# Unread TensorE products at the front and in the last four rounds of a decoder layer

## The chip, the cores and the metric

The kernel runs on one core of one Trainium2 chip. The metric is the device time of one execution in microseconds (us). A NeuronCore has TensorE (PE in the profile, with its weight loads as PEld), VectorE (DVE), ScalarE (ACT), GpSimd (POOL), and SyncE (SP), which here issues the loads and stores. Each engine works through its own instructions in order and waits on semaphores for the others.

## The reference

One decoder layer on `x`, 4 batches of 256 tokens of 256 channels, in float32:

```python
x = layernorm(x + attn(x))        # 16 heads of 128: q, k rms-normed, ALiBi, causal softmax,
                                  # y = P v rms-normed, y @ Wproj
x = layernorm(x + xattn(x, ctx))  # 256x256 softmax of ctx queries and keys, applied to x
x = layernorm(x + ffn(x))         # sigmoid(q(x) q(Wg)^T) * (q(x) q(Wu)^T), then q(h) q(Wd)^T
```

`q` rounds activations to 8-bit steps per token and weights to -1, 0, 1 times a scale.

## The kernel before

**Front.** Tokens stand in 8 tiles of 128 (two per batch). SP loads `x` of batch 0, the first head's three weight pieces (`w_raw`), the other batches of `x`, the cross-attention weights and context, the second head's weights, and then the feed-forward weights and `Wproj`. POOL sets the constants first, each with a count on `s_const`: `ident`, `ones`, `minus_half`, `round_col` are counts 1 to 4, and the identity, its bf16 copy and two more memsets make 8. PE waits for 8, turns batch 0 of `x` (`turn_x(0)`, L410: four 128x128 transposes), ACT rounds the result to `xT_hi` (L661), DVE splits the first weights (L831, L833) and then takes the remainder `xT_lo` (L816).

**Attention.** 64 steps (16 heads by 4 batches), pipelined over steps, the first 16 unrolled. A step of PE is: `qkv(0)`, six products of 128x384 for the first token tile (L520; hi and lo parts by two halves of the channels), the transposes of the normed q and k of the step before (L533), `qkv(1)` for the second tile, and the scores and sums of earlier steps (L557 to L577). The normed q and k come by way of ACT squares (L700) and a copy of v (L704), DVE sums (L902), POOL's power (L327) and DVE's product (L896). In step 0 PE also turns the other batches: `turn_x(1)` stands between `qkv(0)` and `qkv(1)`, `turn_x(2)` and the cross-attention weights behind `qkv(1)`.

**Rounds.** Behind attention stand eleven rounds, `m` from -1 to 9, each with work on three token tiles at once: projection and first layer norm of tile `m + 1`, cross-attention and the gate and up products of tile `m`, and the down product of tile `m - 2`. On PE a round is, in this order: transposes of the quantised hidden row `hq` (L609), `fill(0)`, the down product from `hT`, ACT's copy of these transposes (L616, eight products of 128x256), `fill(1)`, transposes of `x1` (L625), `fill(2)`, transposes of `xq` (L632), the cross-attention product (L639), gate and up (L650, eight products of 128x512), `fill(3)`. `fill(i)` issues some of the projections that are left (L460); by the end of round 5 none is left. Rounds 6 to 9 are so without fill, round 7 has no `x1` part, and rounds 8 and 9 have only the transposes of `hq` and the down product. On DVE the down product's result is added at L1012, followed by the moments, `down_scale` (L1016) and `hq` (L1019), which waits for ACT's rounded row (L798).

Of the kernel before, what the change touches and what calls it, by code (L numbers as in the profile page):

```python
# [34 lines left out]
P = 128  # L35
# [3 lines left out]
BANK = 512  # L39


def decoder_kernel(nc, x, ctx_in, wq, wk, wv, wproj, q_rms, k_rms, subln, xwq, xbq, xwk, xbk,
# [16 lines left out]
    CROSS_STEP = 9  # L59
    QUANT_STEP = 10  # L60
    UNROLLED = 16
    FF_STEP = 5
    SPLITS = 3
    VW = D + 1
# [2 lines left out]
    assert D == P and CC == P and T == 2 * P and C == 2 * P and B == 4 and H % 2 == 0  # L67
    assert TRIPS == FC and FF_STEP + 3 == PAIR

    ctx = ExitStack()  # L70
    with ctx:
        def sb(name, shape, dt=F32):
            return ctx.enter_context(nc.sbuf_tensor(name, shape, dt))

        def sem(name):
            return ctx.enter_context(nc.semaphore(name))
# [12 lines left out]
        ident16 = sb("ident16", [P, P], BF16)  # L89
        ones = sb("ones", [P, P])  # L90
# [30 lines left out]
        wgT = sb("wgT", [P, KC, F], BF16)  # L121
# [34 lines left out]
        ps = ctx.enter_context(nc.psum_tensor("ps", [P, 8, BANK], F32))  # L156
# [12 lines left out]
        s_const, s_split_hi, s_split, s_split_dve, s_bias, s_vecs = (sem(n) for n in (  # L169
            "constants_set", "w_hi_split", "w_lo_split", "w_first_split_by_vector", "bias_set", "vecs_scaled"))  # L170
# [35 lines left out]
        def wait(eng, semaphore, count):  # L206

            if not isinstance(count, int) or count > 0:
                eng.wait_ge(semaphore, count)

        def attention_steps(eng, step, depth):

            for n in range(UNROLLED):
                step(n, n // B, n % PAIR, lambda k, n=n: n >= k, n // PAIR)
            with eng.Fori(UNROLLED // PAIR, TRIPS) as trip:
                for j in range(PAIR):
# [4 lines left out]
        def ff_unit(n, j, trip):  # L223

            if isinstance(n, int):
                return ((n - QUANT_STEP) % 3, (n - QUANT_STEP) // 3) if QUANT_STEP <= n < UNROLLED else None
            return (j - FF_STEP, trip) if j >= FF_STEP else None

# [3 lines left out]
        @block.sync  # L232
        def _(sp):
            def load_w(h, r):
                for a in range(3):
                    sp.dma_start(w_raw[:, r, :, a, :], w_d[a][:, :, bass.ds(h * D, D)]).then_inc(s_wraw[r], 16)

            def load_ff(i):
                w = (w_gate, w_up, w_down)[i]
                sp.dma_start(ff_raw[:, i].rearrange("p (k c) -> p k c", c=w.shape[1]),  # L240
                             w.rearrange("(k p) c -> p k c", p=P)).then_inc(s_ff[i], 16)

            def load_x(n, first, last):
                tiles = slice(TT * first, TT * last)
                sp.dma_start(x_sb[:, tiles, :], x_d[:, tiles, :]).then_inc(s_x[n], 16)

            load_x(0, 0, 1)
            load_w(0, 0)
            load_x(1, 1, B)
            sp.dma_start(xw_sb[:, 0, :], xwq).then_inc(s_xw, 16)  # L250
            sp.dma_start(xw_sb[:, 1, :], xwk).then_inc(s_xw, 16)
            sp.dma_start(ctx_sb, ctx_in.rearrange("b (t p) c -> p (b t) c", p=P)).then_inc(s_ctx, 16)
            load_w(1, 1)
            load_ff(0)
            load_ff(1)
            load_ff(2)
            sp.dma_start(wp[:], wproj.rearrange("(h p) c -> p h c", p=P)).then_inc(s_wp, 16)
            sp.wait_ge(s_split_dve, 2)

            with sp.Fori(1, TRIPS) as trip:  # L260
                for r in range(2):
                    sp.wait_ge(s_split, trip * (2 * SPLITS) + SPLITS * (r - 1))
                    load_w(trip * 2 + r, r)
            for u in range(NT):
                sp.wait_ge(s_ln[2], u + 1)
                sp.dma_start(out_d[u], fin[:, u % 2]).then_inc(s_out[u % 2], 16)
            for slot in range(2):
                sp.wait_ge(s_out[slot], 16 * NT // 2)
# [128 lines left out]

        @block.tensor
        def _(pe):
            pe.wait_ge(s_const, 8)  # L400

            def turn_x(b):

                bank = (6, 5, 7, 6)[b]
                pe.wait_ge(s_x[min(b, 1)], 16)
                if b == 3:
                    pe.wait_ge(s_xlo, 1)
                for k in range(KC):
                    for t in range(TT):
                        last = pe.transpose(ps[:, bank, k * T + t * P:k * T + (t + 1) * P],  # L410
                                            x_sb[:, b * TT + t, k * P:(k + 1) * P], ident[:])
                last.then_inc(s_xT, 1)
# [24 lines left out]
            def energies(b):  # L437
# [5 lines left out]
                                     kcT[:, b * T:(b + 1) * T], start=True, stop=True)  # L443
                last.then_inc(s_en, 1)

            turn_x(0)

            def project(u, heads):

# [50 lines left out]
            def step(n, head, j, live, trip):  # L500
                b, r = j % B, j // B
                first = n if isinstance(n, int) else UNROLLED

# [93 lines left out]
            for m in range(-1, NT + 2):  # L597
                u = m - 2

                def fill(i):  # L600
                    for _ in range(min(fills.get(m, (3, 4, 3, 6))[i], len(later))):
                        tile, head = later.pop(0)
                        project(tile, [head])

                if u >= 0:
                    pe.wait_ge(s_sig, min(2 * m - 1, 2 * NT))
                    pe.wait_ge(s_hq, u + 1)
                    for f in range(FC):
                        last = pe.transpose(turned_h[:, f * P:(f + 1) * P], hq[:, f * P:(f + 1) * P], ident16[:])  # L609
                    last.then_inc(s_th, 1)  # L610
                fill(0)
                if u >= 0:
                    pe.wait_ge(s_hT, u + 1)
                    wait(pe, s_mv[2], u)
                    for f in range(FC):
                        last = pe.matmul(ps[:, 3, 0:C], hT[:, f, :], wdT[:, f, :], start=(f == 0), stop=(f == FC - 1))  # L616
                    last.then_inc(s_dn, 1)
                fill(1)
                if m + 1 < NT:
                    pe.wait_ge(s_ln[0], m + 2)  # L620
                    wait(pe, s_sig, 2 * m - 1)
                    if m < 0:
                        pe.wait_ge(s_yT, STEPS)
                    for k in range(KC):
                        last = pe.transpose(ps[:, 4, k * P:(k + 1) * P], x1[:, k * P:(k + 1) * P], ident[:])  # L625
                    last.then_inc(s_t1, 1)
                fill(2)
                if 0 <= m < NT:
                    pe.wait_ge(s_xq, m + 1)
                    wait(pe, s_sig, 2 * m)  # L630
                    for k in range(KC):
                        last = pe.transpose(turned_x[:, k * P:(k + 1) * P], xq[:, k * P:(k + 1) * P], ident16[:])  # L632
                    last.then_inc(s_tq, 1)
                if m + 1 < NT:
                    b = (m + 1) // TT
                    pe.wait_ge(s_x1T, m + 2)
                    wait(pe, s_mv[1], m + 1)
                    for k in range(KC):
                        last = pe.matmul(ps[:, 2, 0:T], x1T[:, k, :], attn[:, b * TT + k, :],  # L639
                                         start=(k == 0), stop=(k == KC - 1))  # L640
                    last.then_inc(s_xm, 1)
                if 0 <= m < NT:
                    pe.wait_ge(s_xqT, m + 1)
                    pe.wait_ge(s_wtc, 3 * FC)
                    for i, (w, done) in enumerate(((wgT, s_gate), (wuT, s_up))):
                        for f in range(2):
                            if i == 1:
                                wait(pe, s_hid, 2 * (m - 1) + f + 1)
                            for k in range(KC):
                                last = pe.matmul(ps[:, 4 + 2 * i + f, :], xqT[:, k, :], w[:, k, f * BANK:(f + 1) * BANK],  # L650
                                                 start=(k == 0), stop=(k == KC - 1))
                            last.then_inc(done, 1)
                fill(3)
# [4 lines left out]
        def _(act):  # L658
# [34 lines left out]
            def step(n, head, j, live, trip):  # L693
                first = n if isinstance(n, int) else UNROLLED

# [108 lines left out]
        def _(dve):  # L804
# [82 lines left out]
            def step(n, head, j, live, trip):  # L887
                first = n if isinstance(n, int) else UNROLLED

# [151 lines left out]
```

## Time and profile before

| | |
|---|---|
| time, median of 3 runs | 432.8 us (432.24 to 433.91) |
| profiled execution: its time, its span | 433.64 us, 431.8 us |
| busy share of the span | PE 92%, PEld 84%, DVE 73%, ACT 61%, POOL 53% |
| chain that ended last, shares | PE 71%, issue 5%, POOL 5%, DVE 4% |
| mean granted clock of PE | 0.984 of full |
| last three of 40 slices, PE busy and PE clock in tenths | 5 4 2 and 9 8 5 |

The span is the part of the profiled execution that the trace covers; 1.84 us of that execution lie outside it. The granted clock is given as a share of full speed, 2.4 GHz; 0.50 is the lower level, 1.2 GHz. It is recorded from its changes, and no change is recorded in the first microseconds, where the durations of equal products have to tell the level. Times of a matmul go from its start to the end of its last column's way through the array, so that matmuls in a stream overlap: the pace of a stream is read from start to start.

### The profile page before, as it was taken

The page shows a single profiled execution, that of the slowest core. Times are in us where ns is not written, and L with a number is a line of the kernel's source. Part 1 is how long each engine was busy: PE and PEld are TensorE (multiplying, and loading weights), DVE is VectorE, ACT ScalarE, POOL GpSimd, SP SyncE. Part 2 cuts the span into 40 slices and gives each one's busy share as a digit, 9 for nine tenths or more (in the row PEclk, how much of TensorE's full clock was granted, in tenths as well). Part 3 has the DMA queues.
Part 4 walks back from the last instruction along what each step waited for, and adds up shares of the span by engine and source line. Part 5 has one row for each costly group of instructions (what it writes and reads, how often), then busy time and mean ns, then how long its engine had stood idle before and what let it go on. Part 6 is the DMA issues. An engine that isn't in the chain of part 4 may idle for free.

```text
span 431.8 us, 9621 instructions
## 1 busy us (share of the span) xinstructions
PE 398.6 (92%) x2606; PEld 362.4 (84%) x2612; DVE 317.0 (73%) x973; ACT 261.4 (61%) x766; POOL 227.0 (53%) x396
## 2 busy tenths in 40 slices
PE   2899979999999999999999999999999899999542
PEld 2889979989999999999999999999998678777321
DVE  1567978987797788779779878877932477667782
ACT  1458867767677677676766767767633244444550
POOL 4354645566676666766667666665411223332423
PEclk9999999999999999999999999999999999999985
DMA  6980100010101101011010110000000000000000
GB/s 198 354 238 2 38 0 17 24 37 2 39 1 38 36 0 36 0 36 36 0 36 0 36 34 2 0 0 0 0 0 2 1 2 14 12 14 12 4 23 24
DMA packets 21751, 14.57 MB, mean 34 GB/s; under 512 B 1760, under 2 KB 21472, under 8 KB 21728
## 3 DMA queue, kind: packets, MB, share of 16 engines
q1 hardware_dynamic: 21008, 14.29, 11.0%
q8 instruction: 11, 0.18, 0.2%
q10 hardware_dynamic: 720, 0.00, 0.1%
q14 instruction: 12, 0.10, 0.1%
HBM read 13.24 MB, written 1.05 MB: 33 GB/s over the span
## 4 chain that ended last, share of the span: by engine, by line
PE 71%; issue 5%; POOL 5%; DVE 4%; ACT 1%; POOLq 0%; DVEq 0%
PE ps L520 23%; PE ps L460 12%; PE ps L533 5%; PE ps L558 5%; PE ps L541 4%; PE ps L566 3%; PE ps L577 3%; PE ps L568 3%; PE ps L567 3%; PE ps L557 3%; PE ps L650 2%; POOL qk_rstd L327 2%; PE ps L616 2%; PE ps L639 2%; POOL y_rstd L322 1%
## 5 line engine op out<-in xcount | busy, mean ns | idle before, releaser
L327 POOL TENSOR_TENSOR qk_rstd<-qk_sum,minus_half 128x2 f32<-128x2 f32 x128 | 88.3, 690 | 99.0 <-DVE qk_sum L902 97.4
L520 PE MATMUL ps<-w_hi,xT_hi 128*128 128x384 f32 x256 | 99.4, 388 | 4.0 <-DVE xT_lo L816 4.0
L520 PE MATMUL ps<-w_hi,xT_lo 128*128 128x384 f32 x256 | 87.2, 341 | 0.0
L520 PE MATMUL ps<-w_lo,xT_hi 128*128 128x384 f32 x256 | 87.1, 340 | 0.0
L902 DVE TENSOR_REDUCE qk_sum<-sq 128x2 f32<-128x258 f32 x128 | 53.6, 419 | 35.2 <-ACT sq L700 33.4
L700 ACT ACTIVATE sq<-ps 128x256 f32<-128x256 f32 x128 | 48.9, 382 | 41.9 <-PE ps L520 41.6
L896 DVE TENSOR_TENSOR qk_n<-ps,qk_rstd 128x256 f32<-128x256 f32 x128 | 54.1, 423 | 17.5 <-POOL qk_rstd L327 16.6
L322 POOL TENSOR_TENSOR y_rstd<-y_sum,minus_half 128x2 f32<-128x2 f32 x64 | 48.5, 757 | 25.1 <-DVE y_sum L909 20.9
L460 PE MATMUL ps<-wp,yT 128*128 128x256 f32 x256 | 60.1, 380 | 0.0
L754 ACT ACTIVATE sqy<-ps 128x258 f32<-128x258 f32 x64 | 24.8, 388 | 56.3 <-PE ps L568 56.3
L520 PEld LDWEIGHTS ps<-w_hi,xT_hi 128*128 128x128 f32 x256 | 48.9, 191 | 5.5 <-POOL w_lo L293 4.4
L460 PEld LDWEIGHTS ps<-wp,yT 128*128 128x128 f32 x256 | 47.0, 190 | 6.1
L520 PEld LDWEIGHTS ps<-w_lo,xT_hi 128*128 128x128 f32 x256 | 49.2, 192 | 1.1 <-issue 1.0
L520 PEld LDWEIGHTS ps<-w_hi,xT_lo 128*128 128x128 f32 x256 | 48.6, 190 | 0.0
L949 DVE CUSTOM_DVE_ANT_0 score<-ps,bias 128x128 f32<-128x128 f32 (+1 forms) x128 | 40.3, 352 | 2.8 <-PE ps L558 2.8
L533 PE MATMUL ps<-ident,qk_n 128*128 128x128 f32 x256 | 38.8, 274 | 1.9 <-DVE qk_n L896 1.4
L373 POOL TENSOR_SCALAR var_eps<-mean_var 128x1 f32<-128x1 f32 x24 | 5.6, 233 | 64.8 <-DVE mean_var L963 64.7
L558 PE MATMUL ps<-kT,qT 128*128 128x256 f32 x128 | 38.2, 380 | 0.0
L928 DVE COPY pT<-ps 128x384 f32<-128x384 f32 x64 | 35.0, 547 | 2.5 <-PE ps L541 2.5
L533 PEld LDWEIGHTS ps<-ident,qk_n 128*128 128x128 f32 x256 | 31.0, 140 | 6.6 <-issue 4.9
L293 POOL TENSOR_TENSOR w_lo<-w_raw,w_hi 128x256 fp32r<-128x256 f32 x46 | 34.1, 741 | 3.9
L704 ACT COPY v_sb<-ps 128x128 f32<-128x128 f32 x128 | 34.0, 266 | 0.0
(130 smaller groups left out, 855.4 us busy)
## 6 DMA issues: line engine op xcount, KB each, us to landing
w_raw<-in_L_attn_Wq SPq DMA_DIRECT2D x16, 128.0 KB, 2.2
w_raw<-in_L_attn_Wk SPq DMA_DIRECT2D x16, 128.0 KB, 2.2
w_raw<-in_L_attn_Wv SPq DMA_DIRECT2D x16, 128.0 KB, 2.3
wp<-in_L_attn_Wproj SPq DMA_DIRECT2D x1, 2048.0 KB, 14.6
ff_raw<-in_L_ffn_w_gate SPq DMA_DIRECT2D x1, 1024.0 KB, 7.0
ff_raw<-in_L_ffn_w_up SPq DMA_DIRECT2D x1, 1024.0 KB, 9.5
ff_raw<-in_L_ffn_w_down SPq DMA_DIRECT2D x1, 1024.0 KB, 10.4
out<-fin SPq DMA_DIRECT2D x8, 128.0 KB, 1.7
```

The costliest lines, as they stand in the source:

```text
L293: pool.tensor_tensor(lo, raw, hi, ALU.subtract).then_inc(s_split, by)
L322: pool.tensor_tensor(y_rstd[:], y_sum[:], minus_half[:], ALU.pow).then_inc(s_ry, 1)
L327: pool.tensor_tensor(qk_rstd[:, t, :], qk_sum[:, t, :], minus_half[:], ALU.pow).then_inc(s_rs[t], 1)
L460: last = pe.matmul(ps[:, u % 2, 0:C], yT[:, h * B + b, t * P:(t + 1) * P], wp[:, h, :], start=(h == 0), stop=(h == H - 1))
L520: last = pe.matmul(ps[:, t, 0:3 * D], xa[:, k, tok], wa[:, r, k * 3 * D:(k + 1) * 3 * D], start=(i == 0), stop=(i == len(parts) - 1))
L533: last = pe.transpose(dst[:, t * P:(t + 1) * P], qk_n[:, t, a, :], ident[:])
L558: pe.matmul(ps_s[:, S1], qT[:, P:T], kT[:], start=True, stop=True).then_inc(s_s, 1)
L700: act.activation(sq[:, t, :, 0:D], ps[:, t, 0:2 * D].rearrange("p (a d) -> p a d", a=2), ACT.Square).then_inc(s_sq[t], 1)
L896: dve.tensor_tensor(qk_n[:, t], ps[:, t, 0:2 * D].rearrange("p (a d) -> p a d", a=2), r, ALU.mult).then_inc(s_qkn[t], 1)
L902: dve.tensor_reduce(qk_sum[:, t, :], sq[:, t], AX.X, ALU.add).then_inc(s_ss[t], 1)
L928: dve.tensor_copy(pT[:], ps_pT).then_inc(s_pT, 1)
L949: last = dve.tensor_tensor_reduce(score[:, s], ps_s[:, s], bias[:, r, s], 1.0, 3e38, ALU.add, ALU.min, neg_max[:, t:t + 1])
```

## The change

Before the wait for all eight constants, PE waits for four and issues six products of `ones` with `ones` (128x128, float32) into PSUM bank 7; behind `turn_x(0)` it issues four more. In rounds 6 to 9 each `fill` issues bf16 products of the identity with the first 512 columns of the gate weights into PSUM bank 0, 12, 12, 12 and 4 in a round, and there is a fifth place for them, `fill(4)`, between the cross-attention product and gate and up. Nothing reads these results.

```diff
+    WARM_FRONT = (6, 4)
+    WARM_BACK = {6: (4, 2, 1, 5, 0), 7: (4, 3, 2, 2, 1), 8: (4, 4, 0, 4, 0), 9: (4, 0, 0, 0, 0)}
...
         @block.tensor
         def _(pe):
+            pe.wait_ge(s_const, 4)
+            for _ in range(WARM_FRONT[0]):
+                pe.matmul(ps[:, 7, 0:P], ones[:], ones[:], start=True, stop=True)
             pe.wait_ge(s_const, 8)
...
+            def keep_running(count, bank):
+
+                for _ in range(count):
+                    pe.matmul(ps[:, bank, 0:P], ones[:], ones[:], start=True, stop=True)
+
             turn_x(0)
+            keep_running(WARM_FRONT[1], 7)
...
                 def fill(i):
+                    for _ in range(WARM_BACK.get(m, (0,) * 5)[i]):
+                        pe.matmul(ps[:, 0, :], ident16[:], wgT[:, 0, 0:BANK], start=True, stop=True)
+                    if i == 4:
+                        return
                     for _ in range(min(fills.get(m, (3, 4, 3, 6))[i], len(later))):
                         tile, head = later.pop(0)
                         project(tile, [head])
...
+                fill(4)
                 if 0 <= m < NT:
                     pe.wait_ge(s_xqT, m + 1)
```

## Rows read from the trace of the kernel before

**Rows 1.** Stretches: busy us of each engine (instructions), granted PE clock, DMA share, GB/s.
```profile
18.00:400.00 382.00, 376.53 (x2493) 347.10 (x2496) 291.72 (x912) 243.48 (x738) 209.48 (x349) 1.00 0.08 25
406.50:417.80 11.30, 4.45 (x34) 2.43 (x34) 9.31 (x24) 5.96 (x9) 4.67 (x11) 1.00 0.04 13
418.00:431.80 13.80, 4.78 (x24) 2.83 (x24) 4.42 (x11) 2.71 (x3) 3.65 (x9) 0.50 0.08 29
```
**Rows 2.** Timeline of PE, front: start us, us, instruction, idle before and releaser.
```profile
4.12 1.09 PE L410 MATMUL ps<-ident,x_sb 128*128 128x128 f32 x4 [4.12 <-DMA x_sb<-in_x]
9.25 0.66 PE L520 MATMUL ps<-w_hi,xT_hi 128*128 128x384 f32 x1 [4.04 <-DVE xT_lo L816]
...
11.30 1.06 PE L410 MATMUL ps<-ident,x_sb 128*128 128x128 f32 x4
12.01 0.67 PE L520 MATMUL ps<-w_hi,xT_hi 128*128 128x384 f32 x1
...
14.08 1.05 PE L410 MATMUL ps<-ident,x_sb 128*128 128x128 f32 x4
...
17.82 0.63 PE L533 MATMUL ps<-ident,qk_n 128*128 128x128 f32 x4 [1.37 <-DVE qk_n L896]
18.29 0.60 PE L410 MATMUL ps<-ident,x_sb 128*128 128x128 f32 x4
18.73 0.60 PE L424 MATMUL ps<-ident,yT 128*128 128x128 f32 x4
19.08 0.42 PE L520 MATMUL ps<-w_hi,xT_hi 128*128 128x384 f32 x1
...
20.21 0.38 PE L557 MATMUL ps<-kT,qT 128*128 128x128 f32 x2
20.43 0.60 PE L558 MATMUL ps<-kT,qT 128*128 128x256 f32 x2
```
**Rows 3.** Timeline of POOL, ACT and DVE, front.
```profile
1.04 0.10 POOL L276 MEMSET round_col<- 128x1 f32 x1
...
5.24 0.58 ACT L661 CAST xT_hi<-ps 128x512 fp32r<-128x512 f32 x1 [0.83 <-PE ps L410]
...
8.47 0.68 DVE L816 TENSOR_TENSOR xT_lo<-ps,xT_hi 128x512 fp32r<-128x512 f32 x1
...
14.59 0.26 ACT L704 COPY v_sb<-ps 128x128 f32<-128x128 f32 x1
...
15.79 0.69 DVE L816 TENSOR_TENSOR xT_lo<-ps,xT_hi 128x512 fp32r<-128x512 f32 x1 [0.64 <-ACT xT_hi L661]
...
17.25 0.42 DVE L896 TENSOR_TENSOR qk_n<-ps,qk_rstd 128x256 f32<-128x256 f32 x1
```
**Rows 4.** DMA issued at 2.77 us: KB each, us to landing.
```profile
x_sb<-in_x SPq DMA_DIRECT2D x1, 768.0 KB, 6.8
```
**Rows 5.** DMA issued at 8.37 us, the last weight piece of the second head.
```profile
w_raw<-in_L_attn_Wv SPq DMA_DIRECT2D x1, 128.0 KB, 4.7
```
**Rows 6.** Timeline of PE, rounds 7 to 9.
```profile
409.63 1.05 PE L616 MATMUL ps<-wdT,hT 128*128 128x256 bf16 x8 [1.10 <-ACT hT L777]
...
414.03 1.03 PE L650 MATMUL ps<-wuT,xqT 128*128 128x512 bf16 x4
416.80 0.61 PE L609 MATMUL ps<-ident,hq 128*128 128x128 bf16 x8 [1.74 <-DVE hq L1019]
418.51 1.89 PE L616 MATMUL ps<-wdT,hT 128*128 128x256 bf16 x8 [1.10 <-ACT hT L777]
422.45 1.01 PE L609 MATMUL ps<-ident,hq 128*128 128x128 bf16 x8 [2.05 <-DVE hq L1019]
```
**Rows 7.** Timeline of ACT and DVE, round 8.
```profile
419.64 1.24 ACT L798 ACTIVATE ff_raw<-ff_raw,round_col,h_inv 128x1024 f32<-128x1024 f32 x1 [1.19 <-DVE h_inv L968]
420.44 0.49 DVE L1012 SCALAR_TENSOR_TENSOR res<-ps,down_scale,x 128x256 f32<-128x256 f32 x1 [0.83 <-PE ps L616]
...
421.62 0.68 DVE L1019 TENSOR_SCALAR hq<-ff_raw 128x1024 bf16<-128x1024 f32 x1
```

## The prediction

> **What bounds the kernel now.** I read the page first (shares of the engines, PE's clock by slices), then the windows for the long middle and the end, then the timelines of both ends. In the middle PE is the bound: from 18 to 400 us it is busy 376.53 of 382 us at a clock of 1.00 [rows 1]. What starts the middle earlier ends it earlier, as long as no load is late. At both ends PE is not the bound, but its own instructions lie on the chain, and there some of them run at half clock.
>
> At the front the reader sees it in equal work at two paces [rows 2]. The six products of `qkv(0)` take from 9.25 to 11.30, 2.05 us; the same six take from 19.08 to 20.21, 1.13 us. Four transposes take from 11.30 to 12.01, 0.71 us, and later from 18.29 to 18.73, 0.44 us. So PE begins at 1.2 GHz and is at 2.4 GHz by 19 us. At the end it is told outright: 1.00 between 406.5 and 417.8, where PE is busy 4.45 of 11.30 us, and 0.50 from 418 on [rows 1]; the down product of eight takes 1.05 us before the fall and 1.89 us behind it [rows 6].
>
> **The change part by part.** It removes nothing. Its gain, if there is one, is a higher clock under instructions that stand on the path; its cost is whatever the new products delay.
>
> *Front, cost.* `round_col`, the fourth constant, is set at 1.14 us [rows 3], so the six products can start there. One 128x128 float32 product costs 0.22 us at full clock (20.21 to 20.43, in two records) [rows 2]. At half clock no such product is shown; by the ratio of the two groups above, 2.05 to 1.13, it is 0.40 us, and by the ratio of the two clocks 0.44 us. I take 0.44: six are 2.6 us and end by 3.8, ahead of the transposes at 4.12, which wait for `x`. The four behind the transposes' start-to-start 0.85 us end by 4.12 + 0.85 + 1.76 = 6.7, and PE has nothing before 9.25 [rows 2]. Should PE be unable to start early (no row shows it at work before 4.12), the six would push the transposes by at most 2.6 us. Their result `xT_hi` is ready at 5.82 and is read at 8.47 [rows 3], a cover of 2.65 us. The cost is 0 at the one end and about 0 at the other; without the cover it would be 2.6.
>
> *Front, gain, if PE is at full clock from 9.25 on.* Its start stays at 9.25, since the weights' loads and their splits set it. Then `qkv(0)` ends its issue at 10.38, `turn_x(1)` at 10.82 and `qkv(1)` at 11.95; `turn_x(2)` follows with its 0.60 us and is done at 12.55, where it was done at 15.13 [rows 2]: 2.58 us earlier. ACT must first square tile 1 and copy its v, which ended 14.85, 0.77 us behind `turn_x(2)`'s start at 14.08 [rows 2, 3]; so it is free at 12.72, and DVE's third remainder, 15.79 before, comes 0.17 us less early than PE allows, by 2.4. Behind it stand the scaled vectors and the normed tile 1 at 17.25, for which PE's transposes at 17.82 wait with 1.37 us of idle [rows 2, 3]; all of that is DVE's own order and moves with it. Loads could take the place of PE: the other batches of `x` land at 2.77 + 6.8 = 9.6, before `turn_x(1)` at 10.4 [rows 4], and the second head's weights at 8.37 + 4.7 = 13.1 [rows 5], before POOL's split at about 13.9 (it stood at 15.9 behind the second power, which comes 2 us earlier). I take 2.4 us, passed on whole by the bound middle. With a clock that rises later than 9.25 the gain is a part of it, down to 0.
>
> *Back, cost.* At full clock four products of 128x512 take 1.03 us from first start to last end [rows 6]. `fill(0)`'s four stand in the wait for `hT`, 1.10 us in each of the four rounds: hidden. `fill(1)`'s and `fill(3)`'s eight of round 8 are at most 2.1 us in a wait of 2.05 us, which itself grows by 0.1 as shown below; since the drain is counted in both, they are hidden too. `fill(3)` of round 7, two products, has 1.74 us. The rest is smaller against its wait. DVE, ACT and POOL read nothing of it. Cost 0 at full clock; at half clock they don't fit (third rival).
>
> *Back, gain, if the clock stays at 1.00.* The down product of round 8 ends at 418.51 + 1.05 = 419.56 instead of 420.40. DVE then adds it at about 419.63 rather than 420.44, 0.81 us earlier, and could begin `hq` at 420.81. But `hq` needs ACT's rounded row, 419.64 + 1.24 = 420.88 [rows 7]: it begins at 420.91, so ACT is late next and 0.71 us is kept of 0.81. The last transposes of `hq` take 0.61 instead of 1.01 us, 0.40 us; the last down product has the same form and 0.84 us as the first [rows 6]. Sum 0.71 + 0.40 + 0.84 = 1.95 us.
>
> *A rule against the front.* The only PE work between the six and the four is transposes, and in round 8 eight transposes at 416.80 did not keep the clock from falling about a microsecond later [rows 1, 6]. The Trainium skill (TensorE: Matmul & The Clock Gate, Part 4: PE-mode transpose) says that a transpose does not count as work for the clock gate as a product does. By that rule the front has a hole of about 0.9 us in its activity, and the sum may lose its first term, 431.7 us, which is the far end of the first rival below; without it, it is 429.3. The trace fits the rule but has no transposes alone for longer.
>
> **Sum.** 433.64, the profiled execution, minus 2.4 minus 1.95 is 429.3 us. The three runs' median, 432.8, lies 0.84 below the profiled time, so a typical execution pays less at half clock than this one; what is left when nothing is paid should be the same for both, so I count from the profiled one.
>
> **Rivals.**
>
> 1. *The front stays at half clock for some or all of its work* (the products come too early or too thinly, or PE falls back in the wait between 6.7 and 9.25). For it: from 9.25 to 14.08 PE worked without a gap and was slow all that time [rows 2], so the rise comes well behind the work that brings it; and ahead of 9.25 stand 2.5 us without any work. Against: six products, the transposes and four products are 5.5 us of nearly unbroken work that starts 8 us ahead of 9.25. Time: between 433.64 - 1.95 = 431.7 and 429.3, most likely 430.2 to 431.7. The three runs of the kernel before lie 1.67 us apart, which a rise at different points of the front could make. The Trainium skill (TensorE: Matmul & The Clock Gate, Part 1) says that the moment does not start from the kernel's start and differs between executions; with that rule each run would draw its own time in this rival's range.
>
> 2. *The products lift nothing*, neither end moves: 432.8 (433.6 by the profiled one). Against it: the kernel's own products did lift the clock before 19 us [rows 2], and these are products of the same form and about the same length.
>
> 3. *The clock falls in the last rounds all the same, and the unread products are then in the way* (slower). Place: round 8 behind the down product. Price: the ratio 1.89 to 1.05 makes eight products 8 x 0.22 x 1.8 = 3.2 us instead of 1.75. They start behind the last start of the slow down product, about 420.2, and end at 423.4, where `hq`'s transposes stood at 422.45: 0.95 us late. The four of round 9 take 1.6 us in a wait of 1.10, of which about 0.2 us of drain comes off: 0.4 more. If the fall already catches round 8's `fill(0)`, 0.4 again. That is 1.4 to 1.8 us: 435.0 to 435.5 without the front's gain, 432.6 to 433.1 with it. It decides from the first product that runs at 0.50 ahead of round 9. Against it: ahead of the fall PE was busy 4.45 us from 406.5 to 417.8 [rows 1]; five products of round 6, twelve of round 7 and four of round 8 add 21 x 0.22 = 4.6 us there, and no wait is left as idle as it was.
>
> **How the numbers follow.** Forecast 0.56: 429.3, its own range 428.4 to 430.2 (0.8 us for a typical run below the profiled one, the rest for the partly risen front). Rival 1 0.30, rival 2 0.06, rival 3 0.08. The range for eight in ten is 428.3 to 431.9: it takes in the forecast and nearly all of rival 1. A measurement of this kernel tells 0.5%, 2.2 us, from no change: faster is below 430.6. Forecast 0.55 and a quarter of rival 1, 0.07, make 0.62 faster; slower, above 435.0, is rival 3 without the front, 0.05; the rest, 0.33, is the same.
>
> **What would show it.** Right at the front: `qkv(0)` at 9.25 takes 1.1 us, and the transposes of q and k start near 15.4. Wrong: 2 us again, or a load as the releaser ahead of `turn_x(1)`. Right at the back: granted clock 1.00 to the last down product, both of them near 1.05 us, `hq` of round 8 released by ACT. Wrong: 0.50 in the last stretch, or PE as the engine that is late ahead of L609 or L616 in rounds 6 to 9. The prediction is wrong altogether if the middle's start moves and its end doesn't.

## The result, and the profile after

| kernel | executions | median us (lowest to highest) | ratio to the kernel before (95% interval) |
|---|---|---|---|
| before | 20 | 433.27 (431.60 to 435.28) | |
| the change | 20 | 432.15 (430.25 to 434.21) | 0.9971 (0.9959 to 0.9984) |

1.1 us faster where 4.3 us off the profiled execution, 3.5 off the first median, were forecast; the time lies outside the range. The profiled execution is one of the quickest of the twenty: 430.29 us, span 428.3, mean granted clock 0.993. The span of all twenty goes from 428.3 to 431.9 us and their mean clock from 0.994 to 0.985, so that this trace shows what the change can do and not what it does as a rule.

The stretches of the kernel after (busy us of PE, PEld, DVE, ACT, POOL with instructions, granted clock, DMA share, GB/s), to be held beside [rows 1]; line numbers shift with the edit, so that L520 of before is L531 here:

```profile
5.90:9.25 3.35, 0.58 (x5) 0.39 (x4) 1.79 (x3) 0.00 (x0) 1.54 (x2) 1.00 1.06 328
9.25:12.70 3.45, 3.37 (x12) 3.31 (x13) 0.42 (x1) 0.76 (x3) 0.16 (x1) 0.51 1.18 301
12.70:18.00 5.30, 4.47 (x32) 4.00 (x31) 3.64 (x10) 3.09 (x10) 3.06 (x5) 1.00 1.09 350
18.00:400.00 382.00, 376.62 (x2494) 346.40 (x2493) 292.72 (x916) 243.60 (x737) 209.61 (x350) 1.00 0.08 25
...
417.00:424.00 7.00, 5.29 (x36) 2.94 (x36) 3.82 (x10) 2.25 (x2) 1.90 (x4) 1.00 0.11 37
```

The end is as forecast: full clock until the last product is done. The front is not. Here a fall of the clock is recorded, and there must have been a rise ahead of it: PE was at 1.00, had 0.58 us of work in the 3.35 us from 5.9 on, and is at 0.51 just when the first real products start. The timeline of PE at the front says the same in durations, beside [rows 2]:

```profile
1.20 2.93 PE L404 MATMUL ps<-ones 128*128 128x128 f32 x12 [1.20 <-POOL round_col L278]
4.14 1.09 PE L415 MATMUL ps<-ident,x_sb 128*128 128x128 f32 x4
5.02 1.46 PE L454 MATMUL ps<-ones 128*128 128x128 f32 x8
9.33 0.66 PE L531 MATMUL ps<-w_hi,xT_hi 128*128 128x384 f32 x1 [2.85 <-DVE xT_lo L832]
...
11.38 1.06 PE L415 MATMUL ps<-ident,x_sb 128*128 128x128 f32 x4
12.09 0.67 PE L531 MATMUL ps<-w_hi,xT_hi 128*128 128x384 f32 x1
12.56 0.40 PE L531 MATMUL ps<-w_lo,xT_hi 128*128 128x384 f32 x1
...
16.39 0.63 PE L544 MATMUL ps<-ident,qk_n 128*128 128x128 f32 x4 [0.82 <-DVE qk_n L912]
```

`qkv(0)` takes from 9.33 to 11.38, 2.05 us, as before. The pace changes at 12.6, and the middle starts at 16.39 instead of 17.82. The change's own cost is next to nothing: the six end at 4.13 (the forecast was 3.8), the transposes start at 4.14 for 4.12, and the wait ahead of 9.33 is still 2.85 us long.

The end of PE and the rows beside it, to be held beside [rows 6, 7]:

```profile
415.30 0.61 PE L624 MATMUL ps<-ident,hq 128*128 128x128 bf16 x8 [1.31 <-DVE hq L1035]
415.75 1.03 PE L613 MATMUL ps<-wgT,ident 128*128 128x512 bf16 x4
417.01 1.05 PE L631 MATMUL ps<-wdT,hT 128*128 128x256 bf16 x8 [0.24 <-ACT hT L793]
417.90 1.89 PE L613 MATMUL ps<-wgT,ident 128*128 128x512 bf16 x8
420.27 0.61 PE L624 MATMUL ps<-ident,hq 128*128 128x128 bf16 x8 [0.48 <-DVE hq L1035]
...
421.98 1.05 PE L631 MATMUL ps<-wdT,hT 128*128 128x256 bf16 x8 [0.24 <-ACT hT L793]
```
```profile
418.15 1.24 ACT L814 ACTIVATE ff_raw<-ff_raw,round_col,h_inv 128x1024 f32<-128x1024 f32 x1 [1.19 <-DVE h_inv L984]
...
419.43 0.69 DVE L1035 TENSOR_SCALAR hq<-ff_raw 128x1024 bf16<-128x1024 f32 x1
```

Taken as differences to before, the eight transposes of round 8 are 1.50 us earlier (415.30 for 416.80), those of round 9 2.18 (420.27 for 422.45), the last down product starts 2.58 earlier (421.98 for 424.56) and the span ends 3.5 earlier. So in these two executions the front gave 1.43, the middle 0.07, the way to `hq` 0.68, the transposes 0.40 and the last product with its tail 0.9. Every fill fits: the wait for `hT` shrinks from 1.10 to 0.24 us, and the eight products of round 8 leave 0.48 of the wait for `hq`. DVE's `hq` starts 0.04 us behind the end of ACT's row, as forecast.

The 1.43 compares two draws. From the start of `qkv(0)` to the transposes of q and k it takes 8.57 us in the profile before, but 7.99, 7.11 and 6.96 in the three later profiles without products at the front (e2, e9, e7 below), because the clock rises at another point in each. With the ten products it takes 7.06 to 7.52 in five profiles (the change, e1, e4, e6, e11), so a part of the 1.43 is the slow draw of the profile before.

The twenty executions fall into three levels of mean clock: 0.993 to 0.994 (six, median 430.5 us, the profiled one among them), 0.989 to 0.990 (eight, 432.2 us) and 0.985 (six, 433.4 us). The section on e9 to e11 takes up what sets them apart.

### The profile page after: what moved, and what is told of

It reads as the page before. It is cut to its first block, busy times and chain, and to the rows that moved or that the text cites. A ratio compares the mean times of both kernels' runs of the same rounds, so it can differ in the third digit from the quotient of the medians.

```text
span 428.3 us, 9747 instructions
## 1 busy us (share of the span) xinstructions
PE 408.7 (95%) x2672; PEld 368.1 (86%) x2672; DVE 316.7 (74%) x973; ACT 261.3 (61%) x766; POOL 226.9 (53%) x396
## 4 chain that ended last, share of the span: by engine, by line
PE 70%; issue 6%; POOL 5%; DVE 4%; ACT 1%; POOLq 0%; DVEq 0%
PE ps L531 24%; PE ps L471 12%; PE ps L544 5%; PE ps L569 5%; PE ps L552 4%; PE ps L577 3%; PE ps L588 3%; PE ps L579 3%; PE ps L578 3%; PE ps L568 3%; PE ps L666 2%; POOL qk_rstd L329 2%; PE ps L654 2%; PE ps L631 1%; POOL y_rstd L324 1%
## 5 line engine op out<-in xcount | busy, mean ns | idle before, releaser
L531 PE MATMUL ps<-w_hi,xT_hi 128*128 128x384 f32 x256 | 99.3, 388 | 2.8 <-DVE xT_lo L832 2.8
L531 PE MATMUL ps<-w_hi,xT_lo 128*128 128x384 f32 x256 | 86.9, 340 | 0.0
L531 PE MATMUL ps<-w_lo,xT_hi 128*128 128x384 f32 x256 | 86.9, 339 | 0.0
L531 PEld LDWEIGHTS ps<-w_hi,xT_hi 128*128 128x128 f32 x256 | 48.8, 191 | 4.2 <-POOL w_lo L295 3.0
L531 PEld LDWEIGHTS ps<-w_lo,xT_hi 128*128 128x128 f32 x256 | 49.1, 192 | 1.1 <-issue 1.0
L531 PEld LDWEIGHTS ps<-w_hi,xT_lo 128*128 128x128 f32 x256 | 48.4, 189 | 0.0
```

The lines of the kernel that those rows point to most:

```text
L531: last = pe.matmul(ps[:, t, 0:3 * D], xa[:, k, tok], wa[:, r, k * 3 * D:(k + 1) * 3 * D], start=(i == 0), stop=(i == len(parts) - 1))
```

## The experiments

Each was timed together with the kernel before. Ratios are to it. Clock is the lowest and highest mean granted clock of an execution.

| run | front | 60 us | 335 us | rounds 6-9 | median us (lowest to highest) | ratio (95%) | clock |
|---|---|---|---|---|---|---|---|
| e1 | 6, 4 | | | | 433.97 (431.68 to 435.91) | 0.9996 (0.9976 to 1.0016) | 0.966 to 0.980 |
| e2 | | | | yes | 430.85 (430.68 to 432.61) | 0.9927 (0.9906 to 0.9949) | 0.993 to 0.998 |
| e3 | 6, 5, 4 | | | yes | 430.65 (429.15 to 432.17) | 0.9925 (0.9895 to 0.9954) | 0.988 to 0.997 |
| e4, the change | 6, 4 | | | yes | 431.59 (429.99 to 433.67) | 0.9954 (0.9935 to 0.9973) | 0.985 to 0.994 |
| e5 | 6, 6, 4, 2 | 8 | | yes | 429.31 (428.73 to 430.75) | 0.9912 (0.9881 to 0.9943) | 0.993 to 0.997 |
| e6 | 6, 4 | 8 | | yes | 430.88 (428.99 to 432.64) | 0.9936 (0.9915 to 0.9958) | 0.988 to 0.996 |
| e7 | | 8 | | yes | 431.26 (429.90 to 433.80) | 0.9956 (0.9935 to 0.9977) | 0.993 to 0.998 |
| e8 | 6, 6, 4, 2 | 8 | | | 431.87 (430.22 to 433.74) | 0.9960 (0.9940 to 0.9981) | 0.973 to 0.984 |
| e9 | | 8 | | | 433.21 (431.15 to 434.20) | 0.9996 (0.9981 to 1.0011) | 0.973 to 0.984 |
| e10, as e5 | 6, 6, 4, 2 | 8 | | yes | 430.46 (429.04 to 430.92) | 0.9930 (0.9909 to 0.9950) | 0.993 to 0.997 |
| e11, the change | 6, 4 | | | yes | 431.46 (430.22 to 433.91) | 0.9968 (0.9948 to 0.9989) | 0.985 to 0.994 |
| e12 | 6, 6, 4, 2 | 8 | 8 | yes | 429.26 (428.95 to 429.63) | 0.9899 (0.9878 to 0.9921) | 0.996 to 0.999 |

In the kernel before the mean clock went from 0.973 to 0.984 (the 63 executions timed beside e5, e9 and e12). The record begins with the first change, so that half speed ahead of a first rise is not in these means: kernels with and without products at the front can't be compared by them. Four groups shared their runs of the kernel before: e1 to e4, e5 to e8, e9 to e11, and e12. Each group ran on a chip of its own, so medians are compared within a group and ratios across groups.

**e1, the front's part alone**

```diff
-    WARM_BACK = {6: (4, 2, 1, 5, 0), 7: (4, 3, 2, 2, 1), 8: (4, 4, 0, 4, 0), 9: (4, 0, 0, 0, 0)}
+    WARM_BACK = {}
```

> Only the ten products at the front; rounds 6 to 9 as before. Theory 1 (the front's products lift the clock, and the idle wait from 6.5 to 9.3 us lets it fall again before the first real product): nothing gained, within 0.3 us of the kernel before on the median, the fall at the end as before (granted clock 0.50 from about 418 on), and in the profile qkv(0) at 9.3 us again about 2 us long. Rival 2 (the 1.4 us by which the middle starts earlier in the profile of the changed kernel come from the products): about 1.4 us faster on the median, the transposes of q and k near 16.4 us.

0.9996: nothing, as theory 1 has it. But its profile did not bear out the detail that `qkv(0)` is slow from its start. In this execution the fall comes later, inside `qkv(0)` (PE):

```profile
9.77 0.33 PE L531 MATMUL ps<-w_hi,xT_hi 128*128 128x384 f32 x1
9.94 0.47 PE L531 MATMUL ps<-w_lo,xT_hi 128*128 128x384 f32 x1
10.21 0.53 PE L531 MATMUL ps<-w_hi,xT_lo 128*128 128x384 f32 x1
```

Four products at 0.17 us a piece, then 0.32. The ten products lifted the clock, it stayed up for 0.8 us of `qkv(0)`, and `turn_x(1)` and all of `qkv(1)` ran slow. The fall, which e3 shows to come from the wait, is here when the kernel's own work is already running. The end missed its expectation too: the clock is at 0.50 from about 412.8 us on, not from 418, which costs part of gate and up of round 7 and the transposes of round 8 as well.

**e2, the rounds' part alone**

```diff
-    WARM_FRONT = (6, 4)
+    WARM_FRONT = (0, 0)
```

> Only the forty products in rounds 6 to 9; the front as before. Theory 1: all of the change's gain, ratio to the kernel before as that of the whole change (0.997, some 1.1 us), at most 0.9955 (1.95 us) if every execution of the kernel before pays in full at the end. Rival 2: at least 0.5 us slower than the whole change. Either: granted clock 1.00 until the last down product has ended, both last down products 1.05 us.

0.9927, at least all of the change's gain, and more than theory 1's cap of 0.9955, which the interval, up to 0.9949, leaves out. The cap took the fall of the profile before for every execution's; e8 shows below that the last rounds can pay more than 1.95 us. e7, the same but for the middle, has 0.9956 on twelve executions, and this one has six, so that luck in the sample may be a part of it. The profiled execution, the slowest of the six, showed something that no theory had. The clock fell in the middle of the kernel (windows, same columns as above, then PE's timeline):

```profile
61.00:63.00 2.00, 0.12 (x2) 0.00 (x0) 1.77 (x6) 0.65 (x3) 1.11 (x2) 1.00 0.00 0
63.00:66.40 3.40, 3.06 (x12) 3.10 (x13) 0.92 (x3) 0.61 (x2) 0.00 (x0) 0.50 0.03 5
```
```profile
63.34 1.08 PE L495 MATMUL ps<-ident,yT 128*128 128x128 f32 x4 [2.21 <-DVE w_inv L875]
64.07 0.67 PE L531 MATMUL ps<-w_hi,xT_hi 128*128 128x384 f32 x1
```

The same place in e4's profile, with the same wait and no fall:

```profile
61.85 0.63 PE L495 MATMUL ps<-ident,yT 128*128 128x128 f32 x4 [2.22 <-DVE w_inv L875]
62.23 0.42 PE L531 MATMUL ps<-w_hi,xT_hi 128*128 128x384 f32 x1
```

From the transposes of q and k in step 1 to those of `hq` in round 8 the middle takes 400.22 us here (17.55 to 417.77), 398.98 before and 398.91 in the change's profile: 1.24 us for one fall.

**e3, the front held**

```diff
-    WARM_FRONT = (6, 4)
+    WARM_FRONT = (6, 5, 4)
...
             keep_running(WARM_FRONT[1], 7)
+            pe.wait_ge(s_wraw[0], 48)
+            keep_running(WARM_FRONT[2], 7)
```

> The whole change with five instead of four products behind the first transposes, and four more that PE issues as soon as the first head's weights are loaded (about 7.4 us), so that the wait ahead of qkv(0) is filled in two pieces. Theory 1: the clock is up and stays up, qkv(0) at 9.3 us takes 1.1 us, the transposes of q and k start near 15.4 us, and the time is 1.0 to 2.4 us below that of the change, 430.0 or less on the median, with less spread. Rival 2: same as the change, within 0.4 us. Rival 3 (only many microseconds of the kernel's own products lift the clock): same or up to 0.3 us slower.

The mechanism of theory 1 was borne out in the profile: the clock stayed at 1.00, `qkv(0)` took 1.11 us (9.71 to 10.82), and the transposes of q and k start at 15.30, though `qkv(0)` started 0.46 us later than before (PE):

```profile
9.71 0.41 PE L533 MATMUL ps<-w_hi,xT_hi 128*128 128x384 f32 x1 [0.75 <-DVE xT_lo L834]
...
10.82 0.60 PE L415 MATMUL ps<-ident,x_sb 128*128 128x128 f32 x4
...
15.30 0.63 PE L546 MATMUL ps<-ident,qk_n 128*128 128x128 f32 x4 [0.72 <-DVE qk_n L914]
```

The size was not: 430.65 on six executions, 0.9 below e4, with intervals that overlap and still 3.0 us from the lowest to the highest, against a forecast of 430.0 or less. The profiled execution again had a fall near 61 us (middle 400.17 us), which is 1.2 us of what was missing.

**e4, the change again**

> The change itself, unaltered, timed beside the others. All theories: 0.997 of the kernel before. Its profile is a second look at the front and at the end: by theory 1 the clock is at half speed at 9.3 us again, and the place of the rise between 12 and 15.5 us sets the start of the middle (16.4 to 17.8 us); by rival 2 the rise is at 12.7 us again.

0.9954, against 0.9971 in the first measurement: overlapping intervals. Its profile shows the clock rising ahead of `qkv(0)`, falling at 9.7 and back at 13.1, so theory 1's statement that it is low at 9.3 and that the middle starts at 16.4 to 17.8 is again too narrow (16.06 here), and rival 2's 12.7 is wrong too. What is common to the change's profiles is a fall between 9.2 and 10.8 and a return behind `qkv(1)`'s start.

**e5 to e8, every wait filled, and each part taken off**

The waits that PE's list of waits names between 18 and 400 us are few; these are its first rows in the kernel after (waits in total, times, longest):

```profile
PE ps L495 <- DVE w_inv L875: 2.2, 1, 2.2
PE ps L640 <- ACT x L797: 2.1, 1, 2.1
```

The first is the wait of e2 and e3; it gets eight products into columns 384 to 511 of the scores' bank, which nothing else uses. At the front two products more go behind the transposes, and the wait ahead of `qkv(0)` is filled in two pieces, behind the loading of the first weights and behind their split:

```diff
-    WARM_FRONT = (6, 4)
+    WARM_FRONT = (6, 6, 4, 2)
...
             keep_running(WARM_FRONT[1], 7)
+            pe.wait_ge(s_wraw[0], 48)
+            keep_running(WARM_FRONT[2], 7)
+            pe.wait_ge(s_split_dve, 2)
+            keep_running(WARM_FRONT[3], 7)
...
+                if first == CROSS_STEP:
+                    for _ in range(8):
+                        pe.matmul(ps[:, 3, 3 * P:4 * P], ones[:], ones[:], start=True, stop=True)
                 if CROSS_STEP <= first < CROSS_STEP + B:
                     turn_cross(first - CROSS_STEP)
```

e5 has both. e6 has `WARM_FRONT = (6, 4)` as the change, e7 `(0, 0)`, and e8 is e5 with `WARM_BACK = {}`.

> The change's products in rounds 6 to 9; at the front six, then six behind the first transposes, four once the first weights are loaded and two once they are split; and in step 9 of attention eight unread float32 products into unused columns of the scores' bank, in PE's wait of 2.2 us for the weight scales near 60 us, where the clock of two profiled runs (back only, front held) fell for 3.4 us. Theory A (three idle places each let the clock fall, at different points in different executions): no execution below mean clock 0.996, spans near the 427.2 to 427.6 us of the best runs of the held front, median 429.0 to 429.6 us, a spread of under 1 us. Rival (the products of e3 already bring what can be had, the 1.1 us in the middle have another cause than the clock): median 430.3 to 431, spread as in e3.

> The change with the eight products in step 9 and nothing else. Theory A: the change's time without the 1.1 to 1.2 us that a part of its executions pay in the middle: 0.3 to 0.6 us below it on the median (some 431.2 us); the front unheld, so 1.2 to 2.0 us above the version with all held. Rival: the same as the change.

> As the run before, without any product at the front. Theory 1 (the change's front products are lost in the wait before 9.3 us): within 0.4 us of the change with the middle held. Rival 2 (they bring about 1.4 us): 1.0 to 1.5 us slower than that.

> Front and middle held as in the first of these runs, rounds 6 to 9 without unread products. The difference to the first is what the last four rounds' products are worth: 1.95 us by the prediction's sum where the fall comes at round 8's down product, up to 3 us if other executions fall earlier; mean clock near 0.98.

e5 came to 429.31 us, but one of five executions had a clock of 0.993 and a span of 428.9, which theory A excluded. By the medians of these four: the change's front products are worth 0.4 us (e7 minus e6; theory 1's bound was 0.4, rival 2's least 1.0, though the intervals overlap), the further ones 1.6 (e6 minus e5, within the expected 1.2 to 2.0), the rounds' products 2.6 (e8 minus e5, between the expected 1.95 and 3). PE's front in e5, to be held beside [rows 2]:

```profile
7.31 1.97 PE L454 MATMUL ps<-ones 128*128 128x128 f32 x12 [1.05 <-DMA w_raw<-in_L_attn_Wv]
9.22 0.41 PE L535 MATMUL ps<-w_hi,xT_hi 128*128 128x384 f32 x1
...
10.36 0.60 PE L415 MATMUL ps<-ident,x_sb 128*128 128x128 f32 x4
...
14.83 0.63 PE L548 MATMUL ps<-ident,qk_n 128*128 128x128 f32 x4 [0.72 <-DVE qk_n L919]
```

From the start of `qkv(0)` to the transposes of q and k are 5.61 us, where 8.57 were in the profile before: 2.96 us. The four other profiles of a held front have 5.59 to 5.62 (e3, e8, e10, e12). e7's profile, without any front product, has 6.96 (9.15 to 16.11): that execution's clock rose early by itself, which is why single profiles of the front mislead.

Why the rounds' products are worth more than 1.95 us in e8's comparison its profile shows: without them the clock fell not once but three times, at about 400, 410.5 and 421 us, and gate and up of rounds 6 and 7 paid too. e9's profile, with the same last rounds, has three falls as well. PE's rows in e8 (compare 1.03 for four such products in [rows 6]):

```profile
402.46 1.65 PE L673 MATMUL ps<-wgT,xqT 128*128 128x512 bf16 x4
403.95 1.03 PE L673 MATMUL ps<-wuT,xqT 128*128 128x512 bf16 x4
...
411.34 1.89 PE L673 MATMUL ps<-wgT,xqT 128*128 128x512 bf16 x4 [0.47 <-ACT xqT L816]
```

**e9 to e11**

e9 is the kernel before with the eight products at 60 us alone, e10 is e5 once more, e11 the change once more.

> Only the eight products in step 9 of attention; front and last rounds as before. Theory A (in a part of the executions the clock falls in PE's wait near 60 us): 0.3 to 0.7 us below the kernel before on the median, and granted clock 1.00 from 58 to 70 us in the profile. Rival: no difference, within 0.2 us.

> The version with front, middle and last rounds held once more, beside the change on the same chip. Theory A: 429.0 to 429.6 us on the median, 2 us or more below the change, ratio to the kernel before 0.990 to 0.992. Rival (its five first executions happened to be good ones): over 430.3 us.

> The change, unaltered, as the measure for the run before: 431.2 to 432.3 us on the median by every theory. In its profile, by theory 1, the clock is at half speed for some microseconds behind 9.3 us.

e9 missed: 0.9996, no gain to be measured, though its profile has 1.00 through the wait. How often the clock falls there in the kernel before is not shown; a fall in few executions, at 1.24 us each, would not be seen under a front and an end that vary by more. e11 came to 431.46 us, as expected, and its profile has the clock low from 10.7 to 14.1 us. e10 missed too: 430.46 us, and four of its six executions had clocks of 0.993 and 0.994. Its profile shows the second of the waits named above, in round 0 (windows, then PE's timeline):

```profile
336.90:340.40 3.50, 3.50 (x12) 2.69 (x11) 0.29 (x1) 0.89 (x3) 0.00 (x0) 0.52 0.00 0
```
```profile
336.61 0.54 PE L647 MATMUL ps<-ident,x 128*128 128x128 f32 x2 [2.06 <-ACT x L804]
336.94 2.77 PE L475 MATMUL ps<-wp,yT 128*128 128x256 f32 x6
```

In e5's profile the same wait brought no fall, and the six projection records take 1.46 us there instead of 2.77. The middle took 400.68 us in e10 and 398.97 in e5: 1.7 us for this fall. The mean clock of the profiled execution is 0.993 with it and 0.997 without, in the same kernel.

That difference, 0.004, is also about what sets the change's levels apart, and the times of its levels lie 1.7 and 1.2 us apart, much as these falls cost. Read so, 17 of its 44 executions (the result, e4, e11) have no fall but the front's, 15 have one more and 12 have two. Levels were read here, not traces: all three profiles of the change are of the highest level. Without products at the front, executions a level below their kernel's highest are rare: one in six in e2 and one in twelve in e7, where e6, with the ten products and the same wait open, has five in twelve (0.988 to 0.990). So the ten products seem to bring more falls in the middle, which would take back part of what they give; why they should was not tried.

**e12, the fourth place**

```diff
                 fill(1)
+                if m == 0:
+                    for _ in range(8):
+                        pe.matmul(ps[:, 3, 3 * P:4 * P], ones[:], ones[:], start=True, stop=True)
                 if m + 1 < NT:
```

> The version with all held and, in round 0, eight more unread float32 products in PE's wait of 2.06 us ahead of the transposes of x1 near 335 us, where the clock of its second profile fell from 336.9 to 340.3 us. Theory A (four idle places, each lets the clock fall in some executions): no execution under mean clock 0.996, spans 426.8 to 427.7 us, median 428.8 to 429.5 us with a spread of under 1 us. Rival (the executions at 428.5 to 429.0 us have another cause): mean clocks of 0.993 and spans of 428.5 us and more in about half of the executions again.

As theory A has it, but for one span 0.1 us above its bound: clocks of 0.996 to 0.999, spans of 427.1 to 427.8 us, 429.26 us with 0.7 us between the lowest and the highest of six, where six of e10 have 1.9 and twenty of the kernel before and of the change 3.7 and 4.0. Six are few: e5 and e10, the same but for this place, had five executions of eleven at 0.993 or 0.994, and at that rate six without one would come up about once in 40 times. The stretches of its profile:

```profile
9.00:18.00 9.00, 8.12 (x54) 7.43 (x55) 5.22 (x13) 4.86 (x14) 3.66 (x6) 1.00 1.12 330
58.00:70.00 12.00, 11.57 (x88) 11.12 (x86) 9.07 (x31) 7.03 (x23) 5.96 (x10) 1.00 0.00 1
332.00:345.00 13.00, 12.72 (x70) 10.44 (x68) 7.15 (x22) 3.69 (x8) 4.14 (x12) 1.00 0.00 1
400.00:424.00 24.00, 17.86 (x108) 9.04 (x108) 17.16 (x41) 11.37 (x15) 7.59 (x17) 1.00 0.05 17
```

It has the lowest ratio, 0.9899 of the kernel before; e5's median is as low (429.31) and its interval overlaps. It beats the change: its highest time is below the change's lowest in each of the three measurements, and its interval (0.9878 to 0.9921) lies below all three of the change's.

## Why the prediction was wrong

*Front, gain: the step that failed.* The sum took 2.4 us "if PE is at full clock from 9.25 on". It is not. The rise itself was forecast rightly (the four products behind the transposes take 1.46 us in the change's profile and 1.75 in e4's, where the rise comes later in them, and in e11's they take 1.92 and the rise comes behind them), but the wait that follows, 2.4 to 2.9 us in the profiles of the change, lets the clock fall again, at 9.3, 9.7 or 10.7 us, and it is back only after 12.7 to 14.1. e3 and e5, with that wait filled, have no fall there. This was the first rival, with 0.30 and a time of 430.2 to 431.7; it should have been the forecast, and it was even a little too quick, because in many executions more is lost in the middle. e1 (0.9996) and e7 minus e6 (0.4 us) show the front's ten products to be worth little, and e6 minus e5 (1.6 us) what holding the clock adds. The row that should have warned was in front of me: at the end the clock fell after a stretch in which PE was not idle but busy 4.45 of 11.30 us [rows 1], and the front's wait was emptier than that.

*The same step, its size.* Held, the front gives 2.96 us against the profile before, not 2.4. Part of the difference is DVE's small product of the scaled vectors, which I moved unaltered: it took 0.68 us beside POOL's `w_lo` before and 0.36 in e5, where it runs ahead of `w_lo`. That is 0.32 of the 0.56. The profile before has the slowest front of the four without front products; against the others the held front gives 1.3 to 2.4 us.

*What the prediction did not see.* Two waits of PE in the middle, 2.2 us near 60 and 2.06 near 335, let the clock fall in some executions. The prediction had a bound middle that passes the front's gain on whole, at 1.00 throughout [rows 1], which is true of the one profiled execution. Of the 2.85 us between the forecast and the median, 1.0 is in the change's profiled execution (430.29 us), where the front gave 1.43 for 2.4. The other 1.9 us lie between that execution and the median, in the levels with one and two falls more. That these are falls in the middle is not shown by a profile of the change itself; it rests on the levels and on e2, e3 and e10, whose code is the same there.

So the absolute level, counted down from the profiled execution, fits a kernel that pays nowhere (e12: 429.26, the forecast 429.3) and not a median of the change, which pays at the front each time (none of its 44 executions is above 0.994) and in the middle often. That the two figures agree so closely is partly luck, as the held front gives 0.56 us more than the sum had.

*Back, cost and gain: right.* All fills hidden at full clock, in every profile. Terms 0.71, 0.40 and 0.84 against 0.68, 0.40 and 0.84 in the trace. On the median it depends on what last rounds without these products pay, 2.6 us by e5 and e8, since in other executions the clock falls earlier than 418 us (e1, e8 and e9). The change as a whole gained only 1.1 to 2.2 us in its three measurements, rather less than this part by itself. The falls in the middle, commoner with the ten products than without, are a cause that the levels point to and no run isolates; e2 is 0.7 us quicker than e4, e7 0.4 us slower than e6, all within their intervals.

*Rival 3* (a fall all the same) did not come: 1.00 up to the last product in all profiles with the rounds' products.

*The rule on transposes.* The Trainium skill (TensorE: Matmul & The Clock Gate, Part 4: PE-mode transpose) says that a transpose does not count as work for the clock gate as a product does. By that rule the prediction feared to lose the rise in the hole between the six and the four. The rise came in each of the profiles with front products, so the hole did not prevent it; no run has transposes alone.

*The moment of the change.* With the first product at 1.20 us in each, the falls at the front come at 9.3, 9.7, 10.0 and 10.7 us, and in the wait near 60 us the clock falls in some profiles and not in others. The Trainium skill (TensorE: Matmul & The Clock Gate, Part 1) says that the moment differs between executions and does not start from the kernel's start; these runs agree.

## What to carry to other kernels

A clock that was lifted has to be kept until the work that needs it; fill the last wait ahead of that work first, behind a semaphore that shows how far the wait has run, and price the filling for both clocks. Where the clock depends on idle waits, one profile shows one draw: list PE's waits wherever they stand (2.06 and 2.2 us did it here) and look at the spread of the times, which was 3.7 us in the kernel before, 1.9 with three places filled (e10) and 0.7 with the fourth. Parts of such a change are told apart with the other draws held still, as in e5 to e8; e9, with front and end left to vary, showed nothing.

## What the runs showed of the hardware

A fall of the clock costs 1.24 and 1.7 us on top of waits of 2.2 and 2.06 us ahead of it, and it can come behind the wait, in the work itself (e1, 10.0 us). With a wait of 2.2 us at the same instruction the clock fell in two profiles (e2, e3) and not in others (before, the change, e1, e4, e11); with that wait filled it fell there in none. The products need no data: `ones` by `ones` lifted and held the clock. And a 128x1 DVE product took 0.68 us in the kernel before and 0.37 in e12 (DVE's timeline of each):

```profile
16.45 0.68 DVE L838 TENSOR_TENSOR vecs<-vecs 128x1 f32<-128x1 f32 x1
```
```profile
14.10 0.37 DVE L864 TENSOR_TENSOR vecs<-vecs 128x1 f32<-128x1 f32 x1
```

Beside it POOL had `w_lo` in the first case, from 16.39 to 17.11, and `w_hi` in the second, from 14.05 to 14.45. Either time DVE's product ends within 0.02 us of POOL's instruction, so that it lasts as long as what is left of that, whatever the operation. In e2 it started just as POOL's `w_lo` did and took 0.15 us. That it waits for POOL was not tried.
